# Two graph layers on one core: the first copy of p1T on VectorE, and the cast of the next x columns in two places of a group's last batch

### What does this kernel compute?

```python
# layer 0: masked attention, 6 heads of 64
q, k, v = heads(x @ Wq + bq), heads(x @ Wk + bk), heads(x @ Wv + bv)
p0 = softmax(q @ k.T / 8 + where(adj, 0, NEG))
x1 = layernorm(x + (p0 @ v) @ Wf + bf)
# layer 1: graph attention, 12 heads of 32
h = x1 @ W1;  th = tanh(h)
logits = leaky_relu(th . w_src + (th . w_dst).T, 0.2), -999 where not adj
p1 = softmax(logits);  f = elu(p1 @ h + b)
gate = sigmoid(x1 @ H_w.T + H_b)
out = layernorm(x1 + gate * f + (1 - gate) * x1)
```

### What does the change do?

In step 3 of a group ScalarE's two casts of the next x columns move from behind the third copy of p1T to two earlier places: the first half stands in front of the exponential fe and of th, the second half behind the evacuation of the third v product and in front of the copy p0T. In every step with a tail the first copy of p1T is made by VectorE, behind the split of sd and in front of cols_R, and no longer by ScalarE. The semaphores waited for and raised are the same.

```diff
@@ ScalarE @@
                     elif qkv:
                         evacuate_v(0)
+                    if qkv and n + 1 < NG and j == 3:
+                        x_hi(g + 1, 0)
                     if has_tail(n, j, 2):
                         act.wait_ge(S["f_ready"], tl - 1)
...
                     if qkv and j == 3:
                         evacuate_v(2)
+                    if qkv and n + 1 < NG and j == 3:
+                        x_hi(g + 1, 1)
                     if att:
                         act.wait_ge(S["p0_turned"], ta + 1)
...
-                    if tail:
-                        turned_p1(tl - 1, 0)
                     if tail:
                         exp1(tl - 1, 8, 12)
...
                     if tail:
                         turned_p1(tl - 1, 2)
-                    if qkv and n + 1 < NG and j == 3:
-                        x_hi(g + 1, 0)
-                        x_hi(g + 1, 1)
@@ VectorE @@
+                def turned_p1(t, q):
+                    dve.wait_ge(S["p1_turned"], 3 * t + q + 1)
+                    if due(t):
+                        dve.wait_ge(S["ph_made"], t)
+                    dve.tensor_copy(p1T[:, 4 * q:4 * q + 4, :], ps_d[:, q, :].rearrange("p (a n) -> p a n", a=4)
+                                    ).then_inc(S[f"p1T_{q}"], 1)
...
                         dve.tensor_copy(sd3[:, :, 2, :], sd_rest[:, 1, :, :]).then_inc(S["sd3_ready"], 1)
+                    if tail:
+                        turned_p1(tt, 0)
                     if gat:
                         dve.wait_ge(S["sd_turned"], tl + 1)
```

### Where does the old version spend its time?

One profiled execution on the slowest core, in us unless ns is written; L12 is line 12 of the kernel. 1 busy time (PEld: TensorE's weight loads), 2 busy tenths in 40 slices (PEclk: granted clock), 3 DMA queues, 4 the chain that ended last, 5 costly groups with the idle time before them and its releaser, 6 DMA issues.

```text
span 1187.0 us, 25718 instructions
## 1 busy us (share of the span) xinstructions
PE 1109.9 (94%) x8428; PEld 902.9 (76%) x8428; DVE 954.3 (80%) x1958; ACT 945.2 (80%) x3447; POOL 543.9 (46%) x717
## 2 busy tenths in 40 slices
PE   6889999999999999999999999999999999997873
PEld 5667887878787787878778788877878877786652
DVE  5457888888888888888888887888888788888875
ACT  3248888888888888888888888888888888878875
POOL 0454544364454435445444544544454454444332
PEclk9899999999999999999999999999999999999997
DMA  9101001020100101010010101002010100100000
GB/s 257 54 2 54 15 25 57 8 68 15 61 15 18 65 8 68 15 60 15 15 63 12 68 15 61 15 8 68 14 68 15 62 15 8 41 15 15 15 14 21
DMA packets 25894, 44.67 MB, mean 38 GB/s; under 512 B 2462, under 2 KB 23714, under 8 KB 25762
## 3 DMA queue, kind: packets, MB, share of 16 engines
q1 hardware_dynamic: 23234, 41.91, 10.4%
q10 hardware_dynamic: 2496, 1.12, 0.5%
q0 software_dynamic: 32, 0.00, 0.0%
HBM read 30.43 MB, written 12.58 MB: 36 GB/s over the span
## 4 chain that ended last, share of the span: by engine, by line
PE 59%; ACT 23%; issue 8%; POOL 5%; DVE 3%; DMA 1%; ACTq 0%; POOLq 0%; DVEq 0%
ACT z L588 15%; PE ps_b L255 15%; PE ps_a L255 12%; PE ps_d L255 9%; PE ps_s L364 4%; ACT p1T L598 3%; PE ps_s L356 3%; PE ps_c L474 3%; POOL xT_lo L921 3%; PE ps_d L464 3%; PE ps_d L452 3%; PE ps_d L448 3%; PE ps_c L482 2%; ACT gate L664 2%; PE ps_b L411 1%
## 5 line engine op out<-in xcount | busy, mean ns | idle before, releaser
L588 ACT ACTIVATE z<-z,s 128x128 f32<-128x128 f32 x768 | 298.8, 402 | 0.5 <-DVE s L798 0.5
L958 POOL TENSOR_SCALAR s<-s 128x1 f32<-128x1 f32 x128 | 28.6, 224 | 311.8 <-DVE s L892 287.2
L973 POOL TENSOR_TENSOR p<-p,s 128x768 f32<-128x768 f32 x64 | 94.3, 1473 | 147.3 <-DVE s L804 147.3
L615 ACT ACTIVATE p<-ps_s,s 128x128 f32<-128x128 f32 x384 | 135.5, 372 | 29.4 <-DVE s L776 29.0
L588 ACT ACTIVATION_READ_ACCUMULATOR z<-z,s 128x1 f32 x768 | 154.4, 201 | 0.0
L464 PE MATMUL ps_d<-ident,z 128*128 128x128 f32 x768 | 120.0, 279 | 18.4 <-ACT z L588 8.9
L908 DVE SCALAR_TENSOR_TENSOR z<-ps_d,z 128x512 f32<-128x512 f32 x192 | 119.2, 676 | 6.3 <-ACT z L685 6.3
L981 POOL TENSOR_TENSOR thw<-th,w_sd 128x768 f32<-128x768 f32 x64 | 117.7, 1839 | 8.7 <-ACT th L636 8.5
L464 PEld LDWEIGHTS ps_d<-ident,z 128*128 128x128 f32 x768 | 90.7, 141 | 33.0 <-ACT gate L664 18.2
L598 ACT ACTIVATE p1T<-ps_d 128x512 f32<-128x512 f32 x192 | 113.4, 591 | 0.7 <-PE ps_d L464 0.7
L921 POOL TENSOR_TENSOR xT_lo<-x_cols,xT_hi 128x768 fp32r<-128x768 f32 x30 | 54.0, 1821 | 112.8 <-ACT xT_hi L555 112.8
(11 more groups left out here) (157 smaller groups left out, 3536.1 us busy)
## 6 DMA issues: line engine op xcount, KB each, us to landing
x_cols<-in_xT_dram SPq DMA_DIRECT2D x16, 768.0 KB, 6.4
xb<-in_x_dram SPq DMA_DIRECT2D x16, 768.0 KB, 4.9
out_dram<-y SPq DMA_DIRECT2D x64, 192.0 KB, 1.8
z<-in_L_gnn_Wq_dram SPq DMA_DIRECT2D x1, 576.0 KB, 6.3
p1T<-in_L_gnn_Wk_dram SPq DMA_DIRECT2D x1, 576.0 KB, 8.2
qT<-in_L_gnn_Wv_dram SPq DMA_DIRECT2D x1, 576.0 KB, 10.6
kT<-in_L_gnn_Wf_dram SPq DMA_DIRECT2D x1, 576.0 KB, 12.8
z<-in_L_gnn_W_dram SPq DMA_DIRECT2D x1, 576.0 KB, 11.6
```

Of the source, the lines that this page charges most:

```text
L588: done = act.activation(z[:, a, :], z[:, a, :], ACT.Exp, bias=neg1[:, a:a + 1], accum_out=sum1[:, a:a + 1])
L615: last = act.activation(p0[:, o, i, :], ps_s[:, o, i * N:(i + 1) * N], ACT.Exp, bias=neg0[:, k:k + 1], accum_out=sum0[:, k:k + 1])
L973: pool.tensor_tensor(p0[:].rearrange("p o i n -> p (o i) n"), p0[:].rearrange("p o i n -> p (o i) n"), inv0.unsqueeze(2).broadcast_to([P, ...
```

### What were the times without the change?

| | before |
|---|---|
| median of 3 runs | 1189.36 us |
| the profiled execution, its own time | 1188.84 us |
| its span | 1187.0 us |
| PE busy | 1109.9 us (94%) |
| VectorE (DVE) busy | 954.3 us (80%) |
| ScalarE (ACT) busy | 945.2 us (80%) |
| GpSimd (POOL) busy | 543.9 us (46%) |
| granted TensorE clock, mean | 0.988 of full speed |
| chain that ended last | PE 59%, ACT 23%, issue 8%, POOL 5%, DVE 3% |

### What was expected?

TensorE, busy for 94% of the span, was taken to bound the kernel. From 1189.4 us, 11 for the casts and 9 for the gate wait came off, giving 1169.4; forecast 1170 us, range 1162 to 1181.

### Faster or slower?

Change in run time: -2.8%.

The kernel takes 1155.18 us (median of 4 runs, 1154.56 to 1157.40) against 1188.82 us before on the same chip: ratio 0.972, 95% interval 0.9703 to 0.9737. It is 33.6 us faster, where 19 were forecast. The profiled execution took 1157.4 us; its span is 31.4 us shorter than before. It was the slowest of the four, 2.2 us over their median, and that is the difference between 31.4 and 33.6.

What follows compares the result with a forecast made beforehand.

Steps and rivals of the forecast that it cites:

- The late cast: End of a group's last batch: ScalarE's one-piece 1.58 us cast delays fT and xT_lo; removing it saves about 11 us.
- a late p0T: Group's last batch: the second half cast makes p0T some 0.2 us late, counted as 0.1 us off each group's 0.8.
- The gaps for the casts: ScalarE idles 0.88 us before th and 1.37 before p0T; half a cast is 0.79 us and the first fits.
- The wait for gate: Every batch with a tail: TensorE's weight load waits 62 times, 18.2 us; moving the first p1T copy saves half, 9 us.
- a floor of its own: TensorE's weight load behind gate cannot start arbitrarily early; one reason to count only half, 9 us.
- the last step of a group would lose it again: VectorE's x1T_lo comes only just in time there, so an earlier TensorE waits for it; another reason for 9 us.
- VectorE's gap: Before cols_R VectorE idles 0.74 us each time; the 0.741 us copy fills it and delays cols_R under 0.05 us.
- the later operand of the logits: ScalarE's rows_L comes later than VectorE's cols_R anyway, so a small delay of cols_R should not matter.
- The rival of 1203 us: VectorE's copy overruns by 0.4 us in 62 batches, 25 us lost against 11 gained; chance of slower 0.05.

### Why was the prediction wrong: both gains priced too low, and gate taken for the whole of the second?

**What made the kernel faster.** Two stops of TensorE went: the one behind ScalarE's late cast, once a group, and the one for gate and rows_L (one of the two operands of the logits) behind ScalarE's first p1T copy, once a batch. Moving the casts alone took the kernel from 1189.5 to 1170.9 us. Moving the first p1T copy alone took it to 1173.2 us. Both together give 1155.2 us against 1188.8 us, so the parts add up and neither hides the other. In the middle of the run a group of four batches takes 69.50 us before, 68.52 with the casts alone, 68.43 with the copy alone and 67.37 with both. The forecast was 1170 us with a range of 1162 to 1181, and the time lies below it.

**The late cast: right cause, too small a size.** The prediction divided TensorE's waits for fT and xT_lo (9.7 us in 18, 3.6 us in 14 times) and had 0.8 us a group, less 0.1 us for a late p0T, 11 us in all. This is the first step that failed: the casts alone gave 18.6 us. Its waits are the idle times of the matmul row, whose matmuls reach over a part of the stop. From the start of the scores to the start of the next q product TensorE took 2.59 us before and 1.50 us after, 1.09 us less. The weight loads' row had 0.76 us for fT and 0.49 us for xT_lo, 1.25 us. With the casts moved alone a group got 0.98 us shorter where the prediction had 0.7 after that 0.1; the waits for gate grew a little at the same time, from 18.2 to 19.2 us in all. In 14 groups that makes 13.7 us. The rest lies at the ends of the run, for which there was no term: 2.3 us came ahead of the first attention batch, 1.0 us in the step behind it and 1.1 us behind the last.

The Trainium skill's page "Perfetto Trace Analysis" (section "Tensor Engine Instruction (MATMUL, LD_WEIGHTS)") says that the profiler estimates the end of a TensorE instruction from its size and does not observe it. This case's trace fits that: at the late cast the matmul row showed 0.77 us of idle time where the starts of the instructions gave 1.09. The same page's section "Identifying the Most-Contended Engine" says that "matmul busy % (`TensorMatrix` occupancy) is not a good measure of how close you are to roofline" and names the work done over the peak and the weight loads' busy share in its place. Here matmuls were busy for 94% of the span and weight loads for 76%; the 2.8% that the change gave fits into what either leaves idle, so no run here shows which is the better measure.

**The gaps for the casts: right.** The prediction said that the first half of the cast fits in front of th, and that the second makes p0T about 0.2 us late. In one last batch after the change:

```profile
563.24 0.85 ACT L555 ACTIVATE xT_hi<-x_cols 128x768 fp32r<-128x768 f32 x1 [0.78 <-PE ps_b L255]
563.99 0.48 ACT L649 ACTIVATE p0T<-ps_s 128x384 f32<-128x384 f32 x1
```

VectorE's half of p0T started at 563.83 in that batch, ScalarE's at 563.99: 0.16 us late. It cost TensorE nothing that the trace shows: its first product with p0T started 1.71 us behind the first transpose of p0 in that batch, before and after. And th started 1.85 us behind ScalarE's first v copy after the change, 1.86 us before.

**The wait for gate: right to name it, wrong to halve it.** The prediction had 18.2 us of waits in 62 steps and counted 9, because the load would have a floor of its own and the last step of a group would lose it again. This is the second step that failed: the copy alone gave 16.3 us. No floor shows: from turning sd to the logits' first matmul TensorE took 1.39 us before and 1.05 us after, 0.34 us less where the weight load's wait was 0.29. With the copy moved alone the four steps of a group got shorter by 0.40, 0.31, 0.32 and 0.06 us. Only the step that leads into the products of v gains next to nothing, 0.06 us, as said: TensorE arrives there earlier and its first weight load for the product that overwrites the transposed x1 (line 255 into ps_b) has a wait of its own, 9.0 us in 18 times over the run. In the trace before, that row had 3.6 us in 4 times. In the middle of the run this load starts 0.07 us behind the end of VectorE's x1T_lo (624.18 against 624.11 us in one group). So one step in four was lost, not half of the gain.

**Gate was not the whole of it.** This is a step of the mechanism that the prediction had wrong: it named gate as the one thing that ScalarE's freed 0.6 us brings forward. With the copy kept on ScalarE but put behind gate, gate came early and the time stayed at 1172.6 us, that of the casts alone (1170.9 us): TensorE waited for rows_L, 30.8 us in all. With a spare copy of 0.625 us put on ScalarE behind gate in the changed kernel it took 1174.6 us, and with the spare copy in the old place 1175.6 us. The gain is ScalarE's time ahead of rows_L, and it was lost in both places ahead of rows_L where that time was spent again. Whether it is also lost behind rows_L no run shows; the wait that came is the one for rows_L.

**VectorE's gap: right.** The prediction said that the copy fills a gap of VectorE before cols_R and hardly delays it. VectorE idled 0.74 us before cols_R, the copy takes it 0.68 us there, and its idle time before cols_R fell from 47.5 to 8.8 us:

```profile
568.02 0.68 DVE L767 COPY p1T<-ps_d 128x512 f32<-128x512 f32 x1
568.73 0.69 DVE L891 TENSOR_TENSOR cols_R<-ps_c,choose 64x512 bf16<-64x512 bf16 x1
```

The copy costs TensorE next to nothing there: with ScalarE's time given back by a spare copy in the old place a group took 68.70 us, 0.18 us over the casts alone, and 0.15 us of that is the spare copy's greater length. That rows_L is the later operand of the logits was right too: in one step after the change it ended at 602.14 us and cols_R at 601.96.

**The other side.** The rival of 1203 us, VectorE late in every step, did not come about in the place chosen. With the copy one instruction later, behind cols_R, the kernel took 1200.1 us, but by a path that the prediction did not name: the logits' first matmul reuses the bank that the copy empties, and waited 38.6 us for it by the matmul row. By the weight loads' row it was 57.5 us, against 9.8 before, and a group was 2.95 us longer than with the change as made.

### What carries over to other kernels?

Where TensorE bounds a kernel, price a stop by the distance between the starts of its instructions, and compare with a step that has no stop. The idle time of the matmul row was too small here by 30% (0.77 of 1.09 us) for the late cast and by far more for gate (1.8 us in all, where removing the stop gave 16.3); the weight loads' row was nearer, but up to 15% off either way (1.25 for 1.09, 0.29 for 0.34). Before a freed stretch on a feeding engine is credited to the next thing waited for, look at the one behind it: gate and rows_L both depended on the same 0.6 us, and bringing forward gate alone gained nothing. A copy that fills a gap must also end before its source bank is reused: one instruction later cost 45 us. And a cost that was counted once a group can stand at the start of the run as well: 2.3 us of the casts' gain lay ahead of the first attention batch.

### What did the runs show of the hardware?

A 128x512 float32 copy out of PSUM took VectorE 0.683 us and ScalarE 0.588 us, and the same size from SBUF took ScalarE 0.625 us. The q product after a stop started 1.13 us behind the transposes of f, and without one 0.63 us behind them, though only 0.25 us of the stop was shown as idle on the matmul row: where both stops were taken away, 1.09 us came back for 0.77 us shown.
